# Two GNN layers on one core: sums of equal rows as sixteen fp32 products in place of forty-eight bf16 ones

**Profiler page.** The page is one execution under the profiler, slowest core; times in us unless marked ns, Lnnn a source line. Parts: engine busy times, 40 slices in busy tenths (PEclk is TensorE's granted clock), DMA queues, the critical chain, the costliest instruction groups (busy, mean ns, idle before and its releaser), DMA issues. The chain is left out here.

```text
span 2965.5 us, 58912 instructions
## 1 busy us (share of the span) xinstructions
PE 2405.2 (81%) x16674; PEld 1689.1 (57%) x16674; DVE 2441.3 (82%) x6275; ACT 2220.1 (75%) x4901; POOL 1893.3 (64%) x1629
## 2 busy tenths in 40 slices
PE   6999988999898988978677777777777777497877
PEld 5777764445444444444455555555555555387777
DVE  7888878999999999988788887878787787376666
ACT  6999988989888888978555565555555555298887
POOL 2556777777777777775378888777777777600000
PEclk9999999999999999999899999899999999799999
DMA  7888874444444444433465666666666666689998
GB/s 253 309 322 306 307 264 132 136 152 153 148 151 134 153 151 149 140 126 114 112 121 115 124 122 117 120 118 118 120 114 124 111 122 116 179 339 423 426 426 345
DMA packets 322699, 556.89 MB, mean 188 GB/s; under 512 B 135424, under 2 KB 211700, under 8 KB 284898
## 3 DMA queue, kind: packets, MB, share of 16 engines
q1 hardware_dynamic: 225714, 447.45, 44.5%
q0 software_dynamic: 96880, 108.25, 18.5%
HBM read 323.07 MB, written 241.15 MB: 190 GB/s over the span
## 5 line engine op out<-in xcount | busy, mean ns | idle before, releaser
L670 POOL DMA_INDIRECT sum_dram<-b_sum,b_at x392 | 636.3, 1623 | 175.1 <-issue 100.6
L585 POOL DMA_INDIRECT a_xs<-in_x,index x352 | 360.1, 1023 | 114.9 <-issue 110.0
L594 POOL DMA_INDIRECT a_xd<-in_x,index x352 | 361.1, 1026 | 107.3 <-issue 102.1
L658 POOL DMA_INDIRECT x_dram<-b_xo,sidx x245 | 255.8, 1044 | 92.3 <-issue 79.1
L1479 PE MATMUL bank<-b_rows,b_same 128*128 128x128 bf16 x4704 | 286.9, 222 | 0.1
L1115 ACT ACTIVATE d_n<-d_x,stat_d_shift,stat_d_rstd 128x128 f32<-128x128 f32 x686 | 283.5, 486 | 0.2 <-DVE stat_d_shift L706 0.2
L1512 PE MATMUL bank<-wo,f_ssp_out 128*128 128x128 f32 x1568 | 224.6, 288 | 65.4 <-DVE f_ssp_out L1061 63.9
L1479 PEld LDWEIGHTS bank<-b_rows,b_same 128*128 128x128 bf16 x4704 | 272.1, 100 | 0.1
L1512 PEld LDWEIGHTS bank<-wo,f_ssp_out 128*128 128x128 f32 x1568 | 200.8, 200 | 82.7 <-DVE f_ssp_out L1061 76.7
L1303 PE MATMUL bank<-ident,d_n 128*128 128x128 f32 x1184 | 192.0, 287 | 65.6 <-DMA d_n<-sum_dram 38.0
L1349 PE MATMUL bank<-wl,turned 128*128 128x128 f32 x1568 | 229.9, 290 | 6.3 <-ACT turned L1112 6.1
(11 more groups left out here) (192 smaller groups left out, 6601.5 us busy)
## 6 DMA issues: line engine op xcount, KB each, us to landing
d_x<-in_x SPq DMA_DIRECT2D x49, 1024.0 KB
x_dram<-d_x SPq DMA_DIRECT2D x49, 1024.0 KB, 4.9
out<-d_x SPq DMA_DIRECT2D x49, 1024.0 KB, 10.2
sum_dram<-zero SPq DMA_DIRECT2D x48, 1024.0 KB
d_x<-x_dram SPq DMA_DIRECT2D x45, 1024.0 KB, 14.1
d_n<-sum_dram SPq DMA_DIRECT2D x25, 1024.0 KB, 11.8
x_end_dram<-a_xo SPq DMA_DIRECT2D x98, 256.0 KB, 3.6
b_x<-x_end_dram SPq DMA_DIRECT2D x98, 256.0 KB
```

The lines of the kernel that those rows point to most:

```text
L585: pool.indirect_dma_start(a_xs[t % DEPTH][:, j * F:(j + 1) * F], None, x, column(t, j)).then_inc(gathered[t % GSEM], 16)
L594: pool.indirect_dma_start(a_xd[t % DEPTH][:, j * F:(j + 1) * F], None, x, column(t, TILES + j)).then_inc(gathered[t % GSEM], 16)
L658: pool.indirect_dma_start(x1_dram, bass.IndirectOffsetOnAxis(ap=sidx[s][:, j:j + 1], axis=0), b_xo[s][:, j * F:(j + 1) * F], None, bounds_ ...
L670: pool.indirect_dma_start(sum_dram, bass.IndirectOffsetOnAxis(ap=b_at[s][:, j:j + 1], axis=0), b_sum[s][:, j * F:(j + 1) * F], None, compu ...
```

**Timings so far.**

| | us |
|---|---|
| median of 3 runs | 2974.87 (2966.71 to 2975.32) |
| the profiled execution, its time | 2967.35 |
| its span | 2965.5 |
| PE busy | 2405.2 (81%) |
| DVE busy | 2441.3 (82%) |
| ACT busy | 2220.1 (75%) |
| POOL busy | 1893.3 (64%) |

**Reference program.**

```python
def _L1_gnn_ref(x, f_ij, rcut_ij, idx_i, idx_j, W_in2f, Wf1, bf1, Wf2, bf2, Wo1, bo1, Wo2, bo2):
    h = x @ W_in2f
    Wij = shifted_softplus(f_ij @ Wf1 + bf1) @ Wf2 + bf2
    Wij = Wij * rcut_ij[:, None]
    msg = h[idx_j] * Wij
    agg = jax.ops.segment_sum(msg, idx_i, num_segments=n_atoms)
    out = shifted_softplus(agg @ Wo1 + bo1) @ Wo2 + bo2
    return out
...
    h = jnp.maximum(_layernorm(x, axis=-1), 0.0)
    x = x + _L1_gnn_ref(h, edge_attr_20, edge_weight, src, dst, ...)
```

**Modification.** The rows are kept in fp32 as one tile instead of three bf16 parts; `b_same`, `b_before` and `ones` become fp32; the passes that make the second and third part go, and each pair of tiles is one fp32 product instead of three bf16 products. The counting products read the same fp32 tiles.

```diff
-        ones = sb("ones", [P, 1], BF16)
+        ones = sb("ones", [P, 1])
...
-            b_rows = at2("b_rows", [P, 3, TILES * F], BF16)
-            b_rest = at("b_rest", [P, TILES * F])
-            b_same = at2("b_same", [P, TILES, C], BF16)
-            b_before = at("b_before", [P, TILES * P], BF16)
+            b_rows = at2("b_rows", [P, TILES * F])
+            b_same = at2("b_same", [P, TILES, C])
+            b_before = at("b_before", [P, TILES * P])
...
@@ VectorE
-                if mid:
-                    dve.wait_ge(b_part1, t)
-                    dve.tensor_tensor(b_rest[:, :], bank[5][:, :], b_rows[o][:, 0, :], ALU.subtract).then_inc(b_rest1, 1)
...
-                    dve.wait_ge(b_part2, t)
-                    dve.tensor_tensor(b_rows[o][:, 2, :], b_rest[:, :], b_rows[o][:, 1, :], ALU.subtract).then_inc(b_part3, 1)
@@ ScalarE
-                    act.activation(b_rows[o][:, 0, :], bank[5][:, :], ACT.Copy).then_inc(b_part1, 1)
+                    act.activation(b_rows[o][:, :], bank[5][:, :], ACT.Copy).then_inc(b_rows_ready, 1)
...
-                if mid:
-                    act.wait_ge(b_rest1, t)
-                    act.activation(b_rows[o][:, 1, :], b_rest[:, :], ACT.Copy).then_inc(b_part2, 1)
@@ TensorE
-                        pe.wait_ge(b_rest1, t - 1)
+                        pe.wait_ge(b_rows_ready, t - 1)
...
-                    pe.wait_ge(b_part3, t - 1)
+                    pe.wait_ge(b_rows_ready, t - 1)
...
-                            for part in range(3):
-                                last = pe.matmul(bank[6][:, i * F:(i + 1) * F], b_same[s][:, j, i * P:(i + 1) * P],
-                                                 b_rows[s][:, part, j * F:(j + 1) * F],
-                                                 start=(j == 0 and part == 0), stop=(j == TILES - 1 and part == 2))
+                            last = pe.matmul(bank[6][:, i * F:(i + 1) * F], b_same[s][:, j, i * P:(i + 1) * P],
+                                             b_rows[s][:, j * F:(j + 1) * F], start=(j == 0), stop=(j == TILES - 1))
```

More of the change, by code:

```diff
@@ L287, in gnn @@
         b_fill_ready = sem("b_fill_ready"); b_t_ready = sem("b_t_ready"); b_msg_ready = sem("b_msg_ready")
-        b_msg_turned = sem("b_msg_turned"); b_part1 = sem("b_part1"); b_rest1 = sem("b_rest1"); b_part2 = sem("b_part2"); b_part3 = sem("b_part3"); b_same_ready = sem("b_same_ready")
+        b_msg_turned = sem("b_msg_turned"); b_rows_ready = sem("b_rows_ready"); b_same_ready = sem("b_same_ready")
         b_before_ready = sem("b_before_ready"); b_count = sem("b_count"); b_dup_ready = sem("b_dup_ready")
```

**Estimate beforehand.** POOL's indirect transfers were taken to bound the stage over edges, so 98 steps gain zero; only its start gains, 3 to 6 us. The sum was 2974.9 less 4, about 2971 us, range 2955 to 2985.

**Outcome.** New time over old: 1.0548, so slower.

The changed kernel takes 3138.76 us (median; the kernel before 2973.76 us): slower, ratio 1.0548, 95% interval 1.0536 to 1.0561, about 163 us. One of its nine timed runs took 6359.82 us; it counts in the median but not in the ratio, and its cause is not known. Its profiled execution took 3117.47 us with a span of 3115.6 us, 150.1 us more than the profiled one of before; the traces of the two kernels are of these executions.

The account below looks back on a forecast made before the run.

Parts of the forecast that it names:

- what bounded the kernel before: Stage over edges: POOL sets the pace, its indirect transfers and own issue filling 189.2 of 200 us, 11.3 us a step.
- the 8 us: Stage over edges: about 8 us between ACT's copy of the sums, ended at 2004.44, and POOL's adds at 2012.35.
- PE stays level within 1 us.: PE, each step over 512 edges: sums 0.5 us less, counting at most 1.5 us, so work level within 1 us.
- The sums: PE, each step: sixteen fp32 products of about 2.3 us replace 48 of 2.84 us, 0.5 us less.
- eight fp32 products take 1.16 us: PE: price of fp32 products read from the profile, 0.145 us each, so sixteen take about 2.3 us.
- The counting: PE, each step: the ten counting products become fp32, by the same price at most 1.5 us.
- None of it lies on POOL's path: 98 steps times zero.: Whole stage over edges: the changes on PE, DVE and ACT alter no step's time, as POOL sets the pace.
- The strongest way to slower: POOL's adds stretch beside DVE's wider fp32 writes, 0.05 us on 392 adds, 20 us, 2995 us; slower given 0.1.

**Why the prediction was wrong.**

The main cause: TensorE's work in a step over 512 edges grew by 2.9 us at full clock, three times what sixteen longer products alone cost, and this lifted a ring of TensorE and ScalarE (each waits for the other once a step) from about 8.9 us (an estimate, 11.8 - 2.9), far under the 11.3 us at which POOL's indirect transfers run, to 11.8 us, over it. Once the ring sets the pace, every spell of half clock on TensorE is paid as well: 69 of 97 steps took some 13.4 us. With nothing but 2.75 us more TensorE time a step, made of repeated bf16 counting products in the kernel before, it took 3103.8 us, ratio 1.0476, beside 1.0548 for the change.

**Right: what bounded the kernel before.** POOL's indirect transfers set the pace of the stage, and the sums came 8 us early. With 1.5 us more TensorE time a step the kernel before took 2970.9 us, ratio 1.0004: there was slack, as forecast. But the 8 us were a lead that is there once, and no slack of each step: a chain that is 1.57 us a step slower than POOL uses them up in about five steps (an estimate, 8 / 1.57). What a step can bear is the pace less the ring, 11.3 - 8.9, about 2.4 us.

**Wrong: "PE stays level within 1 us."** The forecast set 0.5 us less for the sums against at most 1.5 us more for the counting; measured, TensorE's time in a step grew by 2.9 us. This is the term that failed, in two parts.

- The sums: forecast 0.5 us less, because "eight fp32 products take 1.16 us". They were four products. The row of the trace with x8 stands for four products in the code: an fp32 product leaves two records, a bf16 product one. Sixteen take 32 records, 3.82 us at full clock against 2.84 for the forty-eight in bf16, 1.0 us more. One fp32 product takes 3.82 / 16 = 0.239 us, one bf16 product 2.84 / 48 = 0.059 us: four times, where three would have been even. By the Trainium skill, "FP8 and Floating Point Precision", TensorE Precision Notes, true fp32 goes through the array in four passes; the trace agrees, 64 passes against 48 being 1.33 and the times 3.82 / 2.84 = 1.35.
- The counting, ten products of one column: forecast at most 1.5 us in all, measured 2.24 us against 0.34 before, the same miscount of records. It is 1.9 of the 2.9 us. Such a product takes 0.224 us, about as long as one of 128 columns (0.239 us). So the columns are not what is paid; that it is the loading of the 128x128 weights, which both have, is inferred, and no run changed the loads alone. Those of the counting last 192 ns in fp32 and 99 ns in bf16 in the traces. By the Trainium skill, "TensorE: Matmul & The Clock Gate", Weight-path perf modes, the fast load of weights is on for 128 of them where the type is not FP32; the trace agrees in that an fp32 load lasts twice as long, and there are two for each product.

With the counting alone put back to bf16 the changed kernel took 2976.5 us, ratio 1.0014: the sums alone, 1.0 us, stay in the slack, the two parts together do not. The fp32 counting alone, 1.9 us, was not run; in the kernel before, 1.5 us more TensorE time cost nothing and 2.25 us gave a ratio of 1.0176.

**Wrong: "None of it lies on POOL's path: 98 steps times zero."** The forecast priced the whole stage at nothing, since the sums were early. This holds only while TensorE's ring is shorter than POOL's step, and the ring was not computed. TensorE's busy time was not the full load: ScalarE copies the sums out before it normalizes the next rows, so TensorE ends the sums, then waits for the copy (0.60 us), a copy of rows of `x` (0.41) and the normalizing (1.64), apart from what it can do meanwhile; 156.5 us of such idle time in 95 waits, about 1.65 us each. With that copy after the normalizing, and all fp32 products kept, the kernel took 2973.5 us, ratio 1.0019: so it is the ring and not TensorE's throughput that bound the changed kernel. The new wait shows at POOL's adds to `sum_dram`: 220.2 us for the copy of the sums over the stage.

**Not in the forecast: the clock.** From one copy of the sums to the next the changed kernel has 26 steps of about 11.8 us and 69 of about 13.4 us, and in the long ones the granted clock falls to 0.50 during the sums (0.68 in the mean of 5.4 us, against 1.00 where they take 3.8 us). So of the 1.57 us by which a step grew (12.91 - 11.34), about 0.46 us is the longer ring (11.8 - 11.34), 45 us over the stage, and 1.1 us the clock, about 110 us. The split is read from the profiled executions; no run held the clock up. The changed kernel's own executions go with it: the profiled one had a mean granted clock of 0.942 and took 3117.5 us, ten others 0.935 to 0.937 and 3132 to 3141 us. The kernel before had 39 such spells at no visible cost, since POOL was behind. The new ones are of another kind, and they go with the counting and not with the sums. In the changed kernel 70 of 71 began within 1.5 us of the start of the sums, right behind the counting, and none of the 39 in the kernel before did; with fp32 sums and bf16 counting one of 16 did, and with bf16 sums and the counting twelve times over 74 of 76 did.

**The strongest way to slower** was said to be POOL's adds stretched by wider writes of VectorE: they became shorter (1572 ns for 1618). VectorE and ScalarE did get lighter, as forecast (82% to 76% and 75% to 69% busy), and gained nothing. The range of 2955 to 2985 us missed by 154 us, because it allowed for no error in the count of products on an engine thought to be off the path.

**What to carry to other kernels.**

Before an engine is called off the path, compute the length of its ring, its work plus what it waits for in other engines' order, and compare it with the pace; here 11.8 us against 11.3 us made the difference between no cost and 163 us, and moving one copy on ScalarE took it back. A lead of one engine over another is no slack of each step. Count records against the instructions of the code: one fp32 product of 128x128 took as long as four bf16 ones, so three bf16 parts of the rows against exact zeros and ones were the cheaper form, and an fp32 product of one column cost nearly as much as one of 128. When the margin is small, price the engine at its low clock too: here that was 1.1 of the 1.57 us a step.

**What the runs showed of the hardware.**

- The granted clock fell while TensorE was fully busy. In the changed kernel, at 2011.5 to 2013.9 us, the engine issued its one-column fp32 products without idle time at 1.00, and from 2014.5 us, within the sums, the clock was 0.50 (1.2 GHz of 2.4) until about 2017.9 us (length, busy us and instructions of PE, PEld, DVE, ACT and POOL, granted clock, DMA share, GB/s):

```profile
2014.00:2014.50 0.50, 0.50 (x6) 0.50 (x6) 0.40 (x3) 0.00 (x0) 0.50 (x1) 1.00 0.34 38
2014.60:2017.90 3.30, 3.30 (x17) 3.30 (x17) 3.27 (x6) 0.00 (x0) 2.54 (x3) 0.50 0.77 125
```

- In the kernel before it fell behind idle time of TensorE. All 39 spells there began 5 us or more after the start of the sums, at most 1.4 us after a gap in TensorE's work, as at 2018.3 us:

```profile
2015.00:2018.30 3.30, 1.53 (x12) 1.35 (x13) 2.34 (x5) 2.72 (x8) 2.69 (x3) 1.00 0.72 124
2018.40:2024.00 5.60, 4.24 (x21) 2.83 (x20) 3.84 (x7) 1.86 (x3) 3.66 (x4) 0.50 0.77 151
```

- In all 71 spells of the changed kernel TensorE had no gap since the counting began. There were 28 in it with ScalarE's copy moved, for the same products, so the order of the work counts too. In the kernel before with its ten bf16 counting products done seven, ten, twelve and sixteen times over there were 18, 49, 76 and 97. What makes the clock fall in a busy stretch was not settled.
- Where the ring sets the pace, a step with a spell is longer by 1.4 to 1.6 us (12.69 against 11.26 us with the counting ten times over, 13.4 against 11.8 in the changed kernel).
- Ten one-column bf16 products took 0.25 us a pass, one every 25 ns (ten passes in 2.50 us, 2009.86 to 2012.36 us), less than half of the 59 ns at which bf16 products of 128 columns followed each other. In fp32 one took 0.224 us, about nine times as long, where one of 128 columns took four times as long.
